# Block scaling of the feed-forward weights: the product with the inverse scale moves from VectorE to GpSimd

**Profiler page.** One profiled execution on the slowest core, in us unless ns is written; L12 is line 12 of the kernel. 1 busy time (PEld: TensorE's weight loads), 2 busy tenths in 40 slices (PEclk: granted clock), 3 DMA queues, 4 the chain that ended last, 5 costly groups with the idle time before them and its releaser, 6 DMA issues.

```text
span 1447.8 us, 20056 instructions; the slowest of 8 cores (1433.7 to 1447.8 us)
## 1 busy us (share of the span) xinstructions
PE 1314.3 (91%) x6152; PEld 593.7 (41%) x6152; DVE 1050.3 (73%) x1289; ACT 727.0 (50%) x1087; POOL 535.8 (37%) x488
## 2 busy tenths in 40 slices
PE   4899999998988979987988999889888899999996
PEld 2344444443433443322433444334333345554443
DVE  4599989999889946984888858998989637633211
ACT  3767667666666567874446754353543522222100
POOL 2123433423224323676233234554555412333300
PEclk9999999999999999999999999999999999999999
DMA  7969998867375786889985756479575499766643
GB/s 249 266 164 206 239 234 231 223 189 203 116 186 168 233 167 166 233 248 237 241 187 153 162 128 131 109 159 189 134 149 148 95 164 187 139 108 103 114 62 56
DMA packets 277800, 248.88 MB, mean 172 GB/s; under 512 B 229536, under 2 KB 229568, under 8 KB 277696
## 3 DMA queue, kind: packets, MB, share of 16 engines
q1 hardware_dynamic: 240672, 122.75, 42.1%
q0 software_dynamic: 33568, 116.47, 31.0%
q10 hardware_dynamic: 3456, 8.39, 1.9%
HBM read 128.01 MB, written 72.88 MB: 139 GB/s over the span
## 4 chain that ended last, share of the span: by engine, by line
PE 44%; DVE 24%; issue 14%; ACT 7%; DMA 7%; POOL 2%; DVEq 1%; ACTq 0%; SPq 0%; POOLq 0%
PE ps L1911 10%; PE ps L1861 9%; PE ps L1641 7%; PE ps L1676 6%; DVE scl L1298 5%; DVE val L1313 5%; PE ps L1880 3%; PE ps L1890 3%; DVE inv L1304 2%; DMA val<-w_gate 2%; POOL out L1494 2%; DVE val L1316 2%; DVE bnb L1229 2%; PE ps L1766 2%; DMA xb<-x_all 2%
## 5 line engine op out<-in xcount | busy, mean ns | idle before, releaser
L1494 POOL TENSOR_TENSOR out<-val,scl 128x1024 bf16<-128x1024 f32 x126 | 262.2, 2081 | 619.4 <-DVE val L1316 619.1
L1861 PE MATMUL ps<-rg,xqT 128*128 128x512 bf16 (+1 forms) x1536 | 320.1, 366 | 15.2 <-DVE val L1330 15.2
L1641 PE MATMUL ps<-wk,xT 128*128 128x512 bf16 x992 | 233.1, 381 | 9.8 <-ACT ksq L987 7.9
L1861 PEld LDWEIGHTS ps<-rg,xqT 128*128 128x128 bf16 x1536 | 150.5, 99 | 172.7 <-issue 25.7
L1017 ACT ACTIVATE mag<-val 128x1024 f32<-128x1024 f32 x126 | 132.5, 1052 | 160.7 <-DVE val L1306 160.5
L1676 PE MATMUL ps<-kphi,xn 128*128 128x512 bf16 x832 | 196.5, 384 | 8.2 <-DVE gsum L1267 8.2
L1313 DVE SCALAR_TENSOR_TENSOR val<-mag,val 128x1024 f32<-128x1024 f32 x126 | 170.1, 1350 | 40.7 <-ACT mag L1017 40.4
L1316 DVE SCALAR_TENSOR_TENSOR val<-mag,val 128x1024 f32<-128x1024 f32 x126 | 187.7, 1490 | 13.1
L1306 DVE TENSOR_TENSOR val<-val,inv 128x1024 f32<-128x1024 f32 x126 | 154.4, 1226 | 13.5 <-DVE inv L1304 0.5
L1298 DVE TENSOR_REDUCE scl<-val 128x64 f32<-128x1024 f32 x126 | 153.1, 1215 | 7.7 <-DMA val<-w_up 2.4
L1880 PE MATMUL ps<-x2T,c 128*128 128x512 bf16 x512 | 125.7, 403 | 34.5 <-ACT hdT L1197 34.5
(11 more groups left out here) (114 smaller groups left out, 1376.8 us busy)
## 6 DMA issues: line engine op xcount, KB each, us to landing
xb<-x_all SPq DMA_DIRECT2D x64, 512.0 KB, 6.0
val<-w_gate POOLq DMA_DIRECT2D x22, 512.0 KB, 6.6
val<-w_up POOLq DMA_DIRECT2D x22, 512.0 KB, 6.0
hqd<-out POOLq DMA_DIRECT2D x44, 256.0 KB, 3.2
val<-w_down POOLq DMA_DIRECT2D x22, 512.0 KB, 5.6
val<-x_all POOLq DMA_DIRECT2D x16, 512.0 KB, 5.8
x<-x_all SPq DMA_DIRECT2D x16, 512.0 KB, 5.0
y<-x POOLq DMA_DIRECT2D x16, 512.0 KB, 4.8
```

Source lines behind the costliest of these rows:

```text
L1494: engine.tensor_tensor(blk(out[sl][:]), blk(val[sl][:]), scl[sl][:].unsqueeze(2).broadcast_to([128, 64, QB]), ALU.mult).then_inc(G_out, 1)
L1641: mm = engine.matmul(B[k_bank(t, h)][:], xt[:, kc, i * 128:(i + 1) * 128], wk[kc][:, h * 512:(h + 1) * 512], start=kc == 0, stop=kc == 7)
L1861: mm = engine.matmul(bank[:, 0:w], xqT[t // 4][:, kc, (t % 4) * 128:(t % 4 + 1) * 128], ring[occ % 2][m][:, kc, 0:w], start=kc == 0, stop= ...
```

**Timings so far.**

| quantity | value |
|---|---|
| time, median of 3 (lowest to highest) | 1452.25 us (1450.32 to 1454.76) |
| profiled execution, its own time and the span of its slowest core | 1449.44 us, 1447.8 us |
| busy in the span: PE, DVE, ACT, POOL | 91%, 73%, 50%, 37% |
| chain that ended last: PE, DVE, issue, ACT, DMA, POOL | 44%, 24%, 14%, 7%, 7%, 2% |
| product with the inverse scale, DVE L1306, x126 | 154.4 us busy, mean 1226 ns |
| roundings, DVE L1313 and L1316, x126 each | mean 1350 and 1490 ns |
| product with the scale, POOL L1494, x126 | 262.2 us busy, mean 2081 ns |
| POOL L1494 idle ahead of it, mostly for DVE L1316 | 619.4 us |

**Computes.**

```python
def fp4_quant_dequant(x):            # blocks of 16 along the last dimension
    scale = jnp.max(jnp.abs(xb), axis=-1, keepdims=True) / 6.0
    scale = jnp.maximum(scale, jnp.float32(1e-12))
    xn = xb / scale
    idx = jnp.searchsorted(_MID, jnp.abs(xn))
    q = _GRID[idx] * jnp.sign(xn) * scale

gate = fp4_linear(x, w_gate)         # fp4_linear quantizes x and w
y = fp4_linear(x, w_up)
h = jax.nn.silu(gate) * y
return fp4_linear(h, w_down)
# w_gate, w_up: 2816 x 1024, w_down: 1024 x 2816
x = x + attention(layernorm(x)) + ffn(layernorm(x))
```

**Patch.** For the 66 items of kinds g, u and d the product with the inverse scale is issued by GpSimd (`scale_item`) in place of VectorE. It stands in GpSimd's program at the end of the item's beat, behind the finishes of that beat. ScalarE waits for the new semaphore G_u for these items. The x and h items (60) keep the product on VectorE. One semaphore less is used for three small row loads: they now count on L_cb, whose later thresholds grow by 48.

```diff
+            it.on_pool = it.kind in 'gud' and (True)
+            n_vu += not it.on_pool
+            n_gu += it.on_pool
+            it.scaled = n_gu if it.on_pool else n_vu
...
         def item_g(it):
             sl = it.slot
             if it.quant:
-                ac.wait_ge(V_u, it.q)
+                if it.on_pool:
+                    ac.wait_ge(G_u, it.scaled)
+                else:
+                    ac.wait_ge(V_u, it.scaled)
                 if it.before:
                     ac.wait_ge(L_st[sl], it.before)
                 else:
-                    ac.wait_ge(L_cb, 16)
+                    ac.wait_ge(L_cb, 64)
...
             engine.reciprocal(inv[sl][:], scl[sl][:]).then_inc(V_inv, 1)
+            if it.on_pool:
+                return
             ve.wait_ge(V_inv, it.q)
             engine.tensor_tensor(blk(val[sl][:]), blk(val[sl][:]),
                                  inv[sl][:].unsqueeze(2).broadcast_to([128, 64, QB]),
...
-            ve.wait_ge(L_cb, 32)
+            ve.wait_ge(L_cb, 80)
...
+        def scale_item(it):
+            sl = it.slot
+            gp.wait_ge(V_inv, it.q)
+            engine.tensor_tensor(blk(val[sl][:]), blk(val[sl][:]),
+                                 inv[sl][:].unsqueeze(2).broadcast_to([128, 64, QB]),
+                                 ALU.mult).then_inc(G_u, 1)
...
-                engine.dma_start(gamrow[:], d_gamma[:]).then_inc(L_row, 16)
-                engine.dma_start(pbrow[:], d_pb[:]).then_inc(L_row, 16)
-                engine.dma_start(c2row[:], d_c2b[:]).then_inc(L_row, 16)
-        gp.wait_ge(L_row, 48)
+                engine.dma_start(gamrow[:], d_gamma[:]).then_inc(L_cb, 16)
+                engine.dma_start(pbrow[:], d_pb[:]).then_inc(L_cb, 16)
+                engine.dma_start(c2row[:], d_c2b[:]).then_inc(L_cb, 16)
+        gp.wait_ge(L_cb, 48)
...
             for it in by_round[b]:
                 finish_item(it)
+            for it in by_beat[b]:
+                if it.quant and it.on_pool:
+                    scale_item(it)
```

More of the change, by code:

```diff
@@ L268, in build_nc @@
     by_mag = [[] for _ in range(NB + 2)]
-    n_quant = n_pool = n_gam = 0
+    n_quant = n_pool = n_gam = n_vu = n_gu = 0
     uses = [0] * NSLOT
@@ L357, in build_nc @@
     L_id = sem('l_ident')
-    L_row = sem('l_row')
     L_job = sems('l_job', NSLOT)
@@ L434, in build_nc @@
     G_yb = sem('g_yb')
+    G_u = sem('g_u')
     P_tr = sem('p_tr')
@@ L1542, in down_row @@
             gp.wait_ge(A_dn, 2 * t + 2)
-            gp.wait_ge(L_cb, 32)
+            gp.wait_ge(L_cb, 80)
             engine.tensor_tensor(yo[t % 4][:], yo[t % 4][:], gcb[:], ALU.add
```

**Predicted.** TensorE was taken to set the pace in the key and Gram beats, VectorE between the convolutions, GpSimd becoming the limit around the projection. The terms 9 + 2 - 2 = +9 us gave 1461 us, range 1446 to 1475.

**Outcome.** The kernel now needs 0.64% more time.

The changed kernel takes 1458.55 us (median) where the kernel before, measured again beside it, takes 1449.59 us. The ratio is 1.0064 with a 95% interval of 1.0048 to 1.0079: slower by about 9 us.

The account below looks back on a forecast made before the run.

Parts of the forecast that it names:

- The rounding waits for the product; it saves 1.29 us and costs up to 1.93.: Where GpSimd's product meets VectorE's next rounding, the engines exclude each other: a loss of 0.6 to 0.9 us per item or pair.
- Between the convolutions VectorE paces, in about 14 periods, which adds 9 us.: Between the convolutions, VectorE is the chain in about 14 periods of 14 us: adds 8 to 12 us, estimated 9.
- GpSimd becomes the limit around the projection, +2 us.: Around the projection, another 1.93 us fills most of GpSimd's idle time, VectorE's saving is lost: +2 us over eight beats.
- In the key beats TensorE limits, which gives back 2 us.: In the key beats, products partly fall beside unstretched statistics and PSUM sums; TensorE limits, dips near 350 us return 2 us.
- The way to the other side: Most products meet reductions, reciprocals, PSUM reads: 12 us back between convolutions, 5 around projection, about 1435 us; chance of faster 0.14.
- lateness: Theory from the experiments: GpSimd's product queues behind its finishes and takes longer, delaying ScalarE's absolute value and the rounding; no chance given.

**Why the prediction was right, and where its terms were off.**

The forecast was +9 us, to 1461 us; measured were +9 us, from 1449.59 to 1458.55. The mechanism it named is the main cause. That the sum came out to the microsecond is in part luck: its three terms were +9, +2 and -2 us, and the profiles show +5.6, +3.3 and -3.5 us in their stretches. These add up to 5.4; the mean span of the eight cores grew by 7.6 (6.5 to 8.8), and only the slowest core by 9.

**The main cause.** While GpSimd multiplies two SBUF tiles, VectorE can't run an operation with two SBUF inputs, nor the small tensor_scalar. The 66 moved items are 28 in the key beats, 11 around the projection and 27 between the convolutions. The move takes 80.9 us of products from VectorE and gives 69.2 us back as longer roundings (mean 1350 to 1709 ns, and 1490 to 1554) and scale operations (295 to 420 ns). Between the convolutions, where VectorE paces more than half of the periods, the balance is a loss: from 850 to 1190 us the products fell by 31.9 us, and the first rounding and the scale operation grew by 42.6. With the weight items left without any product, on either engine, the stretch took 28.6 us less; with GpSimd's products of the same size beside that, and nobody waiting for them, it took 3.1 us more than before, so their blocking costs 31.7 us. The mean span of the cores was then 5.0 us (3.8 to 6.2) above before, where the same 27 products really moved gave 5.6 (4.6 to 6.5). An extra product on GpSimd for each of the 27 items, with VectorE's kept, made the kernel 34 us slower, though nothing needed its result.

**"The rounding waits for the product; it saves 1.29 us and costs up to 1.93."** Right. Here the profile shows it: a rounding of 2.76 us beside a product of 2.71 us, and a tensor_scalar of 1.78 us where it takes 0.20 alone. The loss was put at 0.6 to 0.9 us for each item or pair. A period here goes from one product of the hidden rows on VectorE to the next, and sixteen of them lie between the convolutions. In nine VectorE did not wait for that product in the kernel before: they took 13.92 to 14.27 us and then 14.75 to 15.83, on average 1.1 us more, core 1. That is more than forecast.

**"Between the convolutions VectorE paces, in about 14 periods, which adds 9 us."** Right in sign, too large in the stretch. With only these 27 items moved the kernel was 8.4 us slower (5.4 to 11.6), the mean span of the cores 5.6 us longer, its stretch 6.8 us; in the changed kernel the stretch grew by 5.6. The step that missed is the count: in nine of the sixteen periods VectorE had no wait, and they lost 9.8 us in all. In the other seven it had waited 1.06 to 4.05 us for ScalarE's hidden values; these became 6.4 us shorter together (4.6 on core 0), so part of the loss was taken back there. The chain of waits from 895 to 971 us in the kernel before, read there as nearly all VectorE's, has 53% on VectorE's lines, 7% on GpSimd and 32% with no wait that the profile shows, so that reading was too strong.

**"GpSimd becomes the limit around the projection, +2 us."** The mechanism is right, the term too small in the stretch. A beat went from 9.38 to 9.93 us, with GpSimd's idle of 2.32 us used up, and the stretch grew by 3.3 us. The sum counted only the 1.93 us of the new product, which by itself fits into the 2.32; no figure behind the forecast gives its 2 us. What filled the rest is that GpSimd's own scaling of the normalised rows went from 2.85 to 3.78 us, as GpSimd is blocked by VectorE's roundings as well. With only these 11 items moved the slowest core took 0.1% more (-0.1 to +0.3%), not told from nothing, but the mean span of the cores grew by 3.0 us (1.9 to 4.1).

**"In the key beats TensorE limits, which gives back 2 us."** Right in sign, too small. With only the 28 items of these beats moved the kernel was faster by 0.3% (0.1 to 0.6%), some 4.6 us, and the mean span of the cores 5.1 us shorter (4.1 to 6.2). There VectorE's busy time fell from 93.9 to 88.9 us in a hundred: from 40 to 490 us its products fell by 34.3 us and 17.6 came back. Part of GpSimd's product lies beside statistics and sums from PSUM, which keep their length (678 and 683 ns on average before, 679 and 673 after).

**The sum.** The three partial moves give +8.4, +1.6 and -4.6 us on the slowest core, +5.4 in all, beside +9 for the whole. The mean spans of the cores, with narrower intervals, give +5.6, +3.0 and -5.1, +3.5 in all, beside +7.6. That is more than their scatter allows, though the kernel before was not measured beside each in the same session: some 4 us come only with the parts together, and their cause stays open.

**The way to the other side** assumed that most products would find VectorE in reductions, reciprocals and reads of PSUM. That holds in the key beats, and the kernel is faster for it. Between the convolutions two items are scaled and then rounded back to back, and the product is ready just when the roundings begin.

**A rival that falls as the main cause** is lateness. With a product of one element for each partition in GpSimd's turn, and ScalarE waiting for it 36 times and 73.3 us, the kernel took the same time (ratio 1.0003, 0.9980 to 1.0026). The small product, 993 ns on average, imitates that only in part. What is left for lateness is the difference between the 27 products moved and the same products with nobody waiting: 0.6 us (-0.6 to 1.7) in the mean span of the cores over all runs, 3.7 us in the stretch in one profile of each.

**Another rival**, the three row loads that moved to another semaphore, falls with the same run: it has them too, and took the same time.

The Trainium skill says in "Perfetto Trace Analysis", section "Optimizing Scalar/DVE Operations", that offloading operations between GpSimd and VectorE might not help because of their shared SBUF read port. The runs agree between the convolutions, where 28.6 us of relief met 31.7 us of blocking, and show in the key beats that it can help: there the move gained some 4.6 us.

**What to carry to other kernels.**

Before an operation goes from VectorE to GpSimd, look at what VectorE does in the microseconds after the operand is ready: if that is an operation with two SBUF inputs, the move costs it up to the length of GpSimd's version (1.93 us here) and saves the length of its own (1.23 us). Move only those whose partner is a reduction, a statistic or a read of PSUM, stage by stage: here the 28 items of the key beats alone would have been a gain, and the 27 between the convolutions turned it into a loss. Busy time that comes back as a longer mean of unchanged operations is the sign to look for, and it is read by stage: over the whole kernel 69.2 of 80.9 us came back, which looks like a gain, while between the convolutions 42.6 came back for 31.9.

**What the hardware showed unexpectedly.**

With GpSimd's product cut to one element for each partition and VectorE's products kept, the small product took 205 ns at the shortest and 1230 ns in the median:

```profile
L1508 POOL TENSOR_TENSOR tok<-inv x66: 205/1230/1237, 78.2 to 1121.4; 128x1 f32<-128x1 f32 x66
```

The timeline tells the two apart. Beside a sum that VectorE reads from PSUM it lasts 0.20 us; begun just behind a product of VectorE, it lasts as long as that:

```profile
210.99 1.28 DVE L1280 TENSOR_TENSOR gsum<-ps,gsum 128x512 f32<-128x512 f32 x2
...
211.82 0.20 POOL L1508 TENSOR_TENSOR tok<-inv 128x1 f32<-128x1 f32 x1
```

```profile
909.65 1.23 DVE L1321 TENSOR_TENSOR val<-val,inv 128x1024 f32<-128x1024 f32 x1
909.69 1.24 POOL L1508 TENSOR_TENSOR tok<-inv 128x1 f32<-128x1 f32 x1 [2.18 <-DVE inv L1317]
```

So a mean of 993 ns for one element is no cost of the operation: it is the same block, seen from GpSimd's side.

In the changed kernel GpSimd is blocked as well: the mean of its scaling of normalised rows, 16 of them, went from 2849 to 3237 ns, and its new product took 1925 to 2719 ns, 2.71 us where a rounding had begun before it.
